# An audio tower on one NeuronCore: nine engine loops replaced by straight-line programs

### What is the reference?

```python
frames -> window, DFT, |.|^2 -> mel (40) -> log -> DCT and projection   # h0: (16, 750, 192)
n1   = layernorm(h0)
q, k, v = low-rank projections of n1, 12 heads of 16
h    = h0 + softmax(q (M k)^T) v
n2   = layernorm(h)
comb = gate(n2)               # softmax over 8 experts, 2 of 4 groups, top 2
out  = h + sum over 8 experts and a shared one of comb * swiglu(h1 * h3) W2
```

### What does the change do?

All nine `Fori` loops become Python loops, so that every batch element is written out, with integers for b, i and so for all waits and DMA addresses:

```diff
-            with sp.Fori(1, B // 4 - 1) as i:
+            for i in range(1, B // 4 - 1):
...
-            with sp.Fori(2, B - 3) as b:
+            for b in range(2, B - 3):
...
-            with pool.Fori(2, B - 2) as b:
+            for b in range(2, B - 2):
...
-            with act.Fori(1, B) as b:
+            for b in range(1, B):
                 square(b)
                 log(b)
...
-            with act.Fori(2, B - 2) as b:
+            for b in range(2, B - 2):
...
-            with dve.Fori(3, B // 2 - 1) as i:
+            for i in range(3, B // 2 - 1):
...
-            with dve.Fori(2, B - 2) as b:
+            for b in range(2, B - 2):
...
-            with pe.Fori(1, B // 4) as i:
+            for i in range(1, B // 4):
...
-            with pe.Fori(2, B - 2) as b:
+            for b in range(2, B - 2):
```

### Where does the old version spend its time?

How to read it: one execution, slowest core, us unless ns; L and a number is a source line. 1 busy time by engine, 2 the same in 40 slices (tenths; PEclk the granted TensorE clock), 3 DMA queues, 4 the chain that set the end, 5 groups by cost and what they waited for, 6 DMA issues and landing times.

```text
span 3519.2 us, 63111 instructions
## 1 busy us (share of the span) xinstructions
PE 3240.1 (92%) x22736; PEld 1851.1 (53%) x22736; DVE 2153.8 (61%) x3828; ACT 1665.5 (47%) x2403; POOL 629.2 (18%) x1097
## 2 busy tenths in 40 slices
PE   6979999999989899998989999899999989999987
PEld 3544455554646555464545546455554645555555
DVE  3228666766657566665756666565766656667545
ACT  1134645545454554545455454544545454554542
POOL 1520120303012120301212030120303012110201
PEclk8578989998999989899998989899998989999889
DMA  5333321202121220212222031222202122121000
GB/s 123 105 105 88 82 36 54 54 14 76 30 69 31 62 43 15 76 31 63 35 62 43 14 76 30 61 36 63 45 14 76 31 60 37 56 44 25 8 7 7
DMA packets 146247, 174.99 MB, mean 50 GB/s; under 512 B 30081, under 2 KB 134874, under 8 KB 143950
## 3 DMA queue, kind: packets, MB, share of 16 engines
q1 hardware_dynamic: 143772, 163.37, 19.3%
q0 software_dynamic: 1280, 7.08, 0.9%
q10 hardware_dynamic: 898, 0.47, 0.1%
HBM read 105.49 MB, written 64.51 MB: 48 GB/s over the span
## 4 chain that ended last, share of the span: by engine, by line
PE 71%; DVE 13%; ACT 6%; issue 6%; DMA 2%; POOL 1%; SPq 1%; ACTq 0%; DVEq 0%; POOLq 0%
PE ps L1109 68%; DVE negm L920 7%; ACT big L738 2%; DVE st L864 1%; PE ps L1195 1%; ACT hn L703 1%; PE ps L1278 1%; ACT rest L670 1%; ACT parts L686 1%; DVE mres L928 1%; POOL h0t L493 0%; DVE mvr L870 0%; DVE onrm L951 0%; DMA qs<-in_w 0%; PE ps L1147 0%
## 5 line engine op out<-in xcount | busy, mean ns | idle before, releaser
L920 DVE TENSOR_REDUCE negm<-ps 125x1 f32<-125x750 f32 x1152 | 1065.3, 934 | 672.2 <-PE ps L1109 662.6
L738 ACT ACTIVATE big<-ps 125x750 f32<-125x750 f32 x1152 | 906.4, 793 | 821.1 <-PE ps L1109 817.6
L1109 PE MATMUL ps<-ks,qs 96*125 96x375 bf16 x2304 | 632.1, 359 | 92.9 <-issue 37.8
L1109 PE MATMUL ps<-qs,ks 99*125 99x375 bf16 x2304 | 660.9, 371 | 55.7 <-DVE negm L920 46.5
L1109 PE MATMUL ps<-big,V 125*32 125x188 f32 (+1 forms) x9216 | 629.8, 355 | 5.3 <-DVE onrm L951 2.6
L1109 PEld LDWEIGHTS ps<-qs,ks 99*125 99x125 bf16 x2304 | 245.3, 144 | 417.4 <-issue 237.4
L1024 DVE SCALAR_TENSOR_TENSOR rest<-ps,fb,h1s 128x375 f32<-128x375 f32 (+1 forms) x448 | 251.7, 603 | 320.4 <-PE ps L1109 315.3
L1109 PEld LDWEIGHTS ps<-ks,qs 96*125 96x125 bf16 x2304 | 310.9, 149 | 257.4 <-issue 118.6
L493 POOL TENSOR_TENSOR h0t<-h0t,onrm 125x384 f32<-125x384 f32 x48 | 48.0, 1001 | 1863.7 <-DVE onrm L951 1863.4
L1109 PEld LDWEIGHTS ps<-big,V 125*32 125x32 f32 x9216 | 201.1, 112 | 334.7 <-issue 326.7
L752 ACT ACTIVATE h1s<-ps,fb,wsc 128x375 f32<-128x375 f32 (+1 forms) x448 | 272.0, 657 | 213.8 <-PE ps L1109 213.8
(11 more groups left out here) (173 smaller groups left out, 3327.8 us busy)
## 6 DMA issues: line engine op xcount, KB each, us to landing
qs<-qk_scratch SPq DMA_DIRECT2D x288, 93.8 KB, 3.5
ks<-qk_scratch SPq DMA_DIRECT2D x288, 93.8 KB, 4.4
qk_scratch<-parts SPq DMA_DIRECT2D x32, 562.5 KB, 4.7
v_scratch<-vtmp SPq DMA_DIRECT2D x16, 1125.0 KB
V<-v_scratch SPq DMA_DIRECT2D x48, 375.0 KB
h_scratch<-h0t SPq DMA_DIRECT2D x16, 562.5 KB
hn<-h_scratch SPq DMA_DIRECT2D x16, 562.5 KB
h0t<-h_scratch SPq DMA_DIRECT2D x16, 562.5 KB
```

What stands on the lines that cost most here:

```text
L738: nc.scalar.activation(halves(probs[:, i % 2, h, :]), slot(s, TP), ACT.Exp).then_inc(exp_done, 1)
L920: V_.tensor_reduce(negm[:, n:n + 1], slot(s, TP), axis=AX.XY, op=MAX, negate=True).then_inc(max_done, 1)
L1109: return nc.tensor.matmul(o, l, r, start=start, stop=stop)
```

### How fast was the old version?

| | us |
|---|---|
| median of 3 runs (3538.19 to 3545.73) | 3539.42 |
| span of the profiled execution, first to last instruction | 3519.2 |
| the difference of these two, taken as what lies around the span | 20.2 |
| bodies 2 to 13, from the first exponential of body 2 to that of body 14 | 2455.8 |
| body 1 (written out), measured the same way | 199.4 |

### Faster or slower?

The kernel now needs 2.4% less time.

The changed kernel takes 3461.31 us (median of 4 runs, 3442.97 to 3472.8) against 3539.78: a ratio of 0.9761 (95% interval 0.9726 to 0.9796), 78.5 us less. The forecast was 3446, with a range from 3416 to 3478.

A forecast was written before the change was run, and what follows sets the result against it. PE, busy 92% of the 3519.2 us span, was taken as the bound, losing time at loop ends. Removing 11 ends wins 93.0, other parts zero: 3426.2 plus 20.2 outside the span gives 3446 us, range 3416 to 3478.

The forecast's parts named there:

- the ends of the layer loops: Bodies 2 to 13: writing out the layer loops of PE, DVE and ACT wins 93.0 us, 8.5 for each of 11 branches.
- The pieces of a body without an end: Sections 0 and 1 at 70.1 us, ffn 68.8, section 2 53.0: sum 191.9, or 199.4 with the gate drop.
- The cross-check from single sections: Section 2 loses 5.4 us at a loop end, sections 0 and 1 2.5 to 4.0 behind it: 87 to 103 for 11.
- the count of gate drops: Bodies among the twelve with half clock behind the gate's product of 30 8-column matmuls, 7.5 us each; forecast six to ten.
- I keep eight: Bodies 2 to 13: eight keep the gate drop at 199.4 us, four stay without it at 191.9, making 2362.8.
- the first rival: Gate drop in nearly every body: all twelve at 199.4 us make 2392.8, a gain of 63.0, time 3476; chance 0.12.
- signs of being wrong: Idle rows on issue inside bodies, bodies staying above 200 us, or a number of gate drops outside six to ten.
- the footing: Median 3539.42 us taken as the profiled span 3519.2 plus 20.2 outside it, so 20.2 was added to the forecast span.
- The other rivals: Few gate drops, 3416 or 3387 us, chance 0.10; idle time is code's fetch, 3539, 0.03; straight line fetches late, 3650, 0.03.
- Late fetches in straight line: Rival: written-out bodies stall on instruction fetches; two for each body, 24 at 8.5 us, give 3650 us; chance 0.03.
- The token stage: Two PE branches back with nothing hidden to win: zero, with three half-clock steps, 15 us, on both sides.

The follow-up runs named there:

- e1_pe_straight: The kernel before with only PE's layer loop written out, the eight other loops kept: 3516.88 us, ratio 0.9938.
- the wide gate: The gate's 30 matmuls widened from 8 to 64 columns by zero columns: 3353.43 us on the changed kernel, 3441.86 us on the kernel before.
- e8_rest_loops_wide: Changed kernel with gate matmuls widened to 64 columns, layer loops of SP and POOL and the four token loops put back: 3346.91 us, ratio 0.9452.

### Why was the prediction right, and where it was not?

**Right: the ends of the layer loops.** They were priced at 8.5 us each from whole bodies, 7.9 to 9.4 from single sections; measured, with the gate's half clock out of the way, 8.0 from the whole times and 8.3 from bodies 2 to 13. The pieces of a body without an end, 191.9 us together, are close to what such bodies took (191.7, and 193.2 where a half clock of 3.4 us falls into section 2). The cross-check from single sections was helped by chance: body 2's section 2, 58.4 us, has such a short half clock in it too, which is not the loop end's.

**Right for the whole, wrong in its parts: who stalls.** The prediction read DVE's and ACT's branches as short and the two as waiting for PE. DVE's branch row shows 62 ns in the kernel with PE's loop written out, and yet DVE's next reduction starts 5.6 us after that branch. DVE's stall is its own: 51.3 us at 11 ends, 4.7 each, with DVE's loop alone. The sum was not hurt, since the change removes all loops; writing out PE's alone would have been forecast at the full gain and gives 23 us.

**Wrong: the count of gate drops.** The step "I keep eight" of twelve failed: the changed kernel has them in all twelve, in 14 or 15 of its 15 bodies in two profiles. That was the first rival, at 0.12; its 2392.8 us for the twelve bodies met 2396.3. More than the rest comes from the half clock of 3.4 us in section 2 of five bodies (54.4 us for 52.9); bodies whose long drop is 17.1 us make up for some of it, with 198.4. "The gate's product itself is untouched" was no reason to keep the count. The three profiles with PE's layer loop and the narrow gate have the long drop in 9 to 11 of 15 bodies, the three with it written out in 14 or 15 (`e1_pe_straight` 14). So drops came back where PE's stalls went; by what way is not shown. Two of the prediction's own signs of being wrong came true: the count is outside six to ten, and five of the twelve bodies stay above 200 us, at 201.

**Wrong: the footing.** I took the 20.2 us between span and median for what lies around the span. The changed kernel's runs show 1.9 us there (3472.8 against a span of 3470.9), and later runs of the kernel before 1.8 to 1.9. So the profiled execution of before took about 3521 us, 18.7 less than the median. It had fewer gate drops than most: 11 long ones in its 15 bodies, and 3441.9 us without drops plus 11 times 7.2 make 3521. For the median of before, 97.9 us above the same kernel with the wide gate (3539.8 less 3441.9), the same estimate gives 13.6 drops.

**Near by luck.** The two errors partly cancel. In the profile of the changed kernel bodies 2 to 13 take 33.5 us more than the sum, what lies ahead of them 8.4 more, what lies behind 2.8 more; that is 44.7. The footing takes off 18.3, and the median is 11.5 below that one execution: 3446.4 and 44.7, less 18.3 and 11.5, is 3461.3. The gain, forecast at 93.0 us, is 78.5: the loops' 88.4, less the 10.0 by which the narrow gate costs the changed kernel more (107.9 against 97.9). These are the same four medians added up another way, and no further check.

**The other rivals.** Late fetches in straight line did not come: PE has no row on issue left, and q8 moves fewer packets. The about 108 ns that the Trainium skill gives for a compare-and-branch ("Advanced Engine Details and Errata", "Control Flow Timing") are near PE's branch that falls through, 83 ns, and far from its taken one, 4607; DVE's and ACT's taken branches show 59 and 45 ns, but their engines then stand. In "Runtime: NRT & Kernel Launch", section "Instruction fetch mechanics", the Trainium skill says that a taken branch to code that is not loaded has to wait for its fetch; the packets of q8 agree (200 with nine loops, 179 with none, and one that lands in each of PE's stalls).

**The token stage** was taken at zero, plus or minus 15 us. Body 2 begins 8.4 us later in the changed kernel's profile (614.7 against 606.3), with the same work; 3.3 us of it are body 1's (202.7 us against 199.4), and from 200 to 290 us the granted clock is 0.59 there against 0.65. Loops put back there change nothing for the worse (`e8_rest_loops_wide`).

### What carries over to other kernels?

In this kernel the layer loops of PE (13 packets of q8 in a turn), DVE and ACT each wait for a fetch at every turn, and only the longest wait is seen; writing out one engine's loop uncovers the next, so write out all that lie on the path. PE's short token loop pays none: it branches back in 213 and 238 ns, and q8 moves no packet between 105 and 232 us. Where code size forbids writing out, moving the loop's head may save part (14.5 us here), and so may more work in each turn (15 us here, at the edge of the noise). And look at the clock's column behind stretches of narrow matmuls: zero columns that cost no time were worth more here than all the loops.

### What did the runs show that I had not expected?

A loop can be made worse by a change far from it: writing out the token loop moved the head of PE's layer loop, and an end went from 8.0 us with all loops to 10.5 with PE's alone. The gate's half clock may also be what made 24 runs of the kernel before spread from 3507.6 to 3562.1 us, but that is not shown: four runs with the wide gate and all loops kept lie within 12.4 us, and the first four of the kernel before lay within 7.5.
